# One elementwise product in place of four for the intra-chunk probabilities, with log(dt) moved into the decays' exponent

## The chip, the cores and the metric

The kernel runs on one core of a Trainium2 chip. The metric is the device time of one execution in microseconds; the median of three executions is given. A profile of one further execution shows what each engine did: PE is TensorE (PEld its weight loads), DVE is VectorE, ACT is ScalarE, POOL is GpSimd, SP the sync engine whose queue issues the DMAs.

## The reference

One transformer layer with modulated layer norms around a gated linear attention (32 query heads, 8 key/value heads, D = 128, chunks of 128 tokens) and a gated feed-forward network. Four sequences of 256 tokens, hidden size 512, all in fp32. What the change touches is the attention within a chunk:

```python
dt = jax.nn.softplus(hidden_states @ Win.T + dt_bias)
A = -jnp.exp(A_log_bias)
g = dt * A
...
xc = chunked(v * dt[..., None])
gc = g.transpose(0, 2, 1).reshape(B, H, NC, CHUNK)
G = jnp.cumsum(gc, axis=-1)
scores = jnp.einsum('bhnid,bhnjd->bhnij', qc, kc)
causal = idx[:, None] >= idx[None, :]
decay = jnp.where(causal, jnp.exp(G[..., :, None] - G[..., None, :]), 0.0)
y_intra = jnp.einsum('bhnij,bhnjd->bhnid', scores * decay, xc)
Glast = G[..., -1:]
k_dec = kc * jnp.exp(Glast - G)[..., None]
cstates = jnp.einsum('bhnjd,bhnje->bhnde', k_dec, xc)
```

Each sequence has two chunks, so the state passed on is that of the first chunk alone.

## The kernel before

The work is laid out by hand, engine by engine; each engine has its own list of instructions, and semaphores are the only order between them. Nothing is scheduled at run time.

The 1024 tokens are 8 tiles of 128 (NT), two per sequence. An opening computes the modulation, the first layer norm, dt and the cumulated decays G, and fills the pipeline. Then `groups` runs over the 8 key/value groups g (a hardware loop over 7 of them, and the last one written out), each with its 4 query heads, and over the 8 tiles t. In one step of a tile TensorE makes the scores of tile t for all four heads at once (`scores`, into the PSUM bank ps_s: 128 keys by 4 x 128 queries), the scores against the first chunk's keys (ps_x), projections of q and of the gate for a coming tile, y (`y_product`, ps_y), the output projection (ps_o) and a sum of squares (ps_ss). fp32 products that need it are split into a rounded high part and a low part and take three matmuls (L68 to L70); "hi" and "lo" in the names are these parts.

The elementwise work of a step is spread over ScalarE (exponentials, squares, rounding to the high parts), VectorE (rotation of q and k, products, low parts) and GpSimd (the sine product of q, and `mask`, which adds -1e30 to the future half of the loaded decays). The decays of a sequence come from DRAM: gT_dram holds G by head and token, `load_dec` broadcasts four heads of it to all partitions into dec, `mask` masks it, and `decays` takes the exponential on ScalarE, head by head, with a bias per key, which is minus G of that key. `probabilities` (L1575) then makes prob = scores x dt x decay on VectorE, head by head, because dt is a scalar per key and head:

```python
for h in range(GRP):
    last = nc.vector.scalar_tensor_tensor(
        prob[:, h], ps_s[:, h * P:(h + 1) * P], scal[:, tile, 1, h:h + 1],
        dec[:, tile // 2 % 2, h, tile % 2], ALU.mult, ALU.mult)
```

`tok` holds three numbers per token and head: minus G, dt, and dt x exp(Glast - G), the last for the scores against the first chunk (`cross_probabilities`). `copy_scalars` copies those of a group's four heads and two tiles to `scal`. They are made in the opening: `decay_rates` ends dt's series and writes dt, TensorE's `cumulative` makes the sums, ScalarE writes minus G, `chunk_end` and `state_weight` make the third. The semaphore `chain` counts the steps of this part; `exp_done` counts ScalarE's.

After tile 3 of group 7 TensorE has no projection left; tiles 4 to 7 are written out one by one and interleaved with the second layer norm (stats, xn, hf) and the first FFN products. Tile 4's probabilities release a load of dec on the sync engine, and behind it stands the load of an FFN weight (raw_gu). The residual is added tile by tile in the same stretch, on GpSimd for tiles 0 to 4 (`residual_tile`) and on VectorE for the others.

## Time and profile before

| | |
|---|---|
| median of 3 runs | 1065.32 us |
| lowest, highest | 1064.6, 1066.32 us |
| the profiled execution | 1066.14 us |
| its span in the profile | 1064.4 us |
| TensorE busy | 1030.6 us |
| VectorE busy | 785.5 us |
| ScalarE busy | 707.6 us |
| GpSimd busy | 215.1 us |
| mean granted clock of TensorE | 0.994 |

The span runs from the first to the last instruction of the profile; the execution's own time has 1.74 us around it. TensorE is the fullest engine. Matmuls are pipelined, so its busy time says that it always had work and not how fast it went; the granted clock is a share of full speed. A busy share over the whole span hides that the opening, the group loop, the written-out half group and the FFN have different limits.

### The profile page before, as it was taken

Reading aid. Unit: us, or ns where it says so; the run is one execution under the profiler, and the core shown is the slowest. Engines: PE = TensorE matmul, PEld = TensorE weight load, DVE = VectorE, ACT = ScalarE, POOL = GpSimd, SP = SyncE. Lnnn points to the kernel's source line nnn. Section 1 sums busy time; section 2 is a strip of 40 time slices with the busy share of each in tenths; the row PEclk is TensorE's granted clock in tenths of the full one; section 3 lists DMA queues with packets and bytes.
Section 4 is the critical chain, followed back from the end, with each engine's and each line's share of the span. In section 5 each row is a group of like instructions: output and inputs, shape, how many; then the busy total and the mean of one; then the engine's idle time right before and its main releaser. Section 6 shows DMA issues by size and latency. Waiting matters only on the chain.

```text
span 1064.4 us, 14465 instructions
## 1 busy us (share of the span) xinstructions
PE 1030.6 (97%) x4678; PEld 804.4 (76%) x4678; DVE 785.5 (74%) x1543; ACT 707.6 (66%) x1373; POOL 215.1 (20%) x132
## 2 busy tenths in 40 slices
PE   5989999999999999999999999999999798999998
PEld 3767777777777777777777777777777467888786
DVE  6668887887888888878887887888887885334322
ACT  3457877877788788878877877788777655233300
POOL 2212221211222221112121211212223520000000
PEclk8999999999999999999999999999999999999999
DMA  8432411220131013102411220131032303111011
GB/s 312 139 144 65 129 26 40 79 79 20 39 118 39 20 39 118 39 20 65 126 26 39 79 79 20 39 118 39 20 99 60 99 21 128 60 40 60 20 40 40
DMA packets 37947, 74.09 MB, mean 70 GB/s; under 512 B 3264, under 2 KB 19936, under 8 KB 35616
## 3 DMA queue, kind: packets, MB, share of 16 engines
q1 hardware_dynamic: 37056, 73.30, 21.6%
q10 hardware_dynamic: 864, 0.43, 0.1%
q8 instruction: 16, 0.26, 0.1%
q14 instruction: 11, 0.09, 0.0%
HBM read 69.38 MB, written 2.24 MB: 67 GB/s over the span
## 4 chain that ended last, share of the span: by engine, by line
PE 89%; DVE 3%; DMA 3%; issue 2%; ACT 2%; POOL 1%; SPq 0%; DVEq 0%; ACTq 0%; POOLq 0%
PE ps_q_gt L68 14%; PE ps_q_gt L70 14%; PE ps_q_gt L69 14%; PE ps_ss_o L68 5%; PE ps_ss_o L70 5%; PE ps_ss_o L69 5%; PE ps_s_y L798 5%; PE ps_kv_x L70 3%; PE ps_kv_x L69 3%; PE ps_kv_x L68 3%; PE ps_s_y L807 2%; PE ps_kv_x L821 2%; PE ps_s_y L68 2%; PE ps_s_y L69 2%; PE ps_s_y L70 2%
## 5 line engine op out<-in xcount | busy, mean ns | idle before, releaser
L1861 POOL TENSOR_TENSOR q_sin<-q_sin,cst 128x512 f32<-128x512 f32 x64 | 89.5, 1398 | 304.8 <-ACT q_sin L1001 304.8
L1575 DVE SCALAR_TENSOR_TENSOR prob<-ps_s_y,scal,dec 128x128 f32<-128x128 f32 x252 | 70.8, 343 | 76.7 <-PE ps_s_y L798 76.7
L68 PE MATMUL ps_q_gt<-hT_hi,wq_hi 128*128 128x512 f32 x256 | 124.7, 487 | 1.2 <-DVE q_cos L1385 1.2
L1849 POOL TENSOR_TENSOR dec<-dec,future 128x1024 f32<-128x1024 f32 x31 | 74.4, 2401 | 248.6 <-ACT expg L1020 248.6
L68 PE MATMUL ps_ss_o<-wo_hi,z_hi 128*128 128x512 f32 x260 | 103.7, 399 | 1.6 <-DVE z_lo L63 1.6
L68 PE MATMUL ps_q_gt<-hT_hi,wg_hi 128*128 128x512 f32 x256 | 103.6, 405 | 0.0
L70 PE MATMUL ps_ss_o<-wo_hi,z_lo 128*128 128x512 f32 x260 | 102.5, 394 | 0.0
L69 PE MATMUL ps_ss_o<-wo_lo,z_hi 128*128 128x512 f32 x260 | 102.3, 394 | 0.0
L69 PE MATMUL ps_q_gt<-hT_lo,wg_hi 128*128 128x512 f32 x256 | 101.1, 395 | 0.0
L70 PE MATMUL ps_q_gt<-hT_hi,wg_lo 128*128 128x512 f32 x256 | 100.8, 394 | 0.0
L70 PE MATMUL ps_q_gt<-hT_hi,wq_lo 128*128 128x512 f32 x256 | 100.5, 393 | 0.0
L69 PE MATMUL ps_q_gt<-hT_lo,wq_hi 128*128 128x512 f32 x256 | 99.8, 390 | 0.0
L1030 ACT ACTIVATE dec<-dec,scal 128x128 f32<-128x128 f32 x256 | 81.1, 389 | 1.1 <-DVE dec L1476 1.1
L1042 ACT ACTIVATE sq_parts<-sq_sum 64x512 fp32r<-64x512 f32 x60 | 38.0, 633 | 58.8 <-DVE sq_sum L1594 57.2
L68 PE MATMUL ps_q_gt<-hT_hi,wgu_hi 128*128 128x512 f32 x176 | 70.0, 398 | 4.3 <-DVE raw_q L1730 2.3
L68 PE MATMUL ps_kv_x<-wkv_hi,hT_hi 128*128 128x256 f32 x256 | 73.7, 288 | 0.0
L69 PE MATMUL ps_kv_x<-wkv_lo,hT_hi 128*128 128x256 f32 x256 | 73.2, 286 | 0.0
L70 PE MATMUL ps_kv_x<-wkv_hi,hT_lo 128*128 128x256 f32 x256 | 73.2, 286 | 0.0
L70 PE MATMUL ps_q_gt<-hT_hi,wgu_lo 128*128 128x512 f32 x176 | 69.2, 393 | 0.0
L69 PE MATMUL ps_q_gt<-hT_lo,wgu_hi 128*128 128x512 f32 x176 | 69.1, 393 | 0.0
L68 PEld LDWEIGHTS ps_q_gt<-hT_hi,wq_hi 128*128 128x128 f32 x256 | 48.1, 188 | 25.2 <-issue 15.6
L798 PE MATMUL ps_s_y<-qT,kT 128*128 128x512 f32 x128 | 65.9, 596 | 1.3 <-issue 0.7
(272 smaller groups left out, 2613.1 us busy)
## 6 DMA issues: line engine op xcount, KB each, us to landing
dec<-gT_dram SPq DMA_DIRECT2D x32, 512.0 KB, 5.6
raw_q<-wq_in SPq DMA_DIRECT2D x32, 256.0 KB, 2.7
raw_g<-wg_in SPq DMA_DIRECT2D x32, 256.0 KB, 2.9
raw_o<-wo_in SPq DMA_DIRECT2D x8, 1024.0 KB, 7.0
raw_pair<-wkv_in SPq DMA_DIRECT2D x8, 512.0 KB, 4.5
raw_pair<-wgu_in SPq DMA_DIRECT2D x7, 512.0 KB, 3.3
raw_gu<-wgu_in SPq DMA_DIRECT2D x6, 512.0 KB, 3.3
x<-x_in SPq DMA_DIRECT2D x2, 1024.0 KB, 9.9
```

The costliest lines, as they stand in the source:

```text
L68: pe.matmul(out, w_hi, x_hi, start=first, stop=False)
L69: pe.matmul(out, w_hi, x_lo, start=False, stop=False)
L70: return pe.matmul(out, w_lo, x_hi, start=False, stop=last)
L798: nc.tensor.matmul(ps_s.rearrange("p (h i) -> p h i", h=GRP), kT[:, b % 2, c * P:(c + 1) * P], qT[:, half, :, rows_of(t)], start=True, sto ...
L807: nc.tensor.matmul(ps_y, v[:, b % 2], cross[:].rearrange("p h i -> p (h i)"), start=True, stop=False)
L821: nc.tensor.matmul(ps_x.rearrange("p (h i) -> p h i", h=GRP), kT[:, b % 2, 0:P], qT[:, half, :, rows_of(t + 1)], start=True, stop=True).th ...
L1030: last = nc.scalar.activation(cell, cell, ACT.Exp, bias=scal[:, bn * CPB + c, 0, h:h + 1])
L1042: nc.scalar.activation(sq_parts[0:64], sq_sum[:], ACT.Copy).then_inc(sqhi_done, 1)
L1575: last = nc.vector.scalar_tensor_tensor(prob[:, h], ps_s[:, h * P:(h + 1) * P], scal[:, tile, 1, h:h + 1], dec[:, tile // 2 % 2, h, tile % ...
L1849: nc.gpsimd.tensor_tensor(cells, cells, future[:].unsqueeze(1).broadcast_to([P, GRP * CPB, CHUNK]), ALU.add).then_inc(mask_done, 1)
L1861: nc.gpsimd.tensor_tensor(q2, q2, sinT, ALU.mult).then_inc(qsin_done, 1)
```

## The change

dt is no longer multiplied onto the scores. Its logarithm is added to the exponent's bias, so that the decay's exponential gives dt x decay, and the scores need one product with no scalar, for all four heads in one instruction. dt is kept above 1e-20 for the logarithm. In the opening ScalarE takes the logarithm of dt (zs2, into zq), and VectorE adds it to minus G (`decay_bias`) after `chunk_end` has read minus G. tok and scal hold two numbers instead of three.

```diff
--- before.py
+++ after.py
@@ -28,6 +28,7 @@
 LANE = 32
 EXP_CAP = 1e18
 MASKED = -1e30
+DT_FLOOR = 1e-20
 POOL_TILES = 5
 FIRST_W = 2
 W_ORDER = list(range(IT)) + list(range(FIRST_W))
@@ -46,7 +47,7 @@
 CHAIN_SQUARE = CHAIN_ABS + 4
 CHAIN_G = CHAIN_SQUARE + 1 + len(SERIES) + 4
 CHAIN_DIFF = CHAIN_G + 1
-CHAIN_END = CHAIN_DIFF + 1
+CHAIN_END = CHAIN_DIFF + 2
 GUARD_END = 4
 
 SA, CA, GA, SB, CB, GB = range(6)
@@ -87,7 +88,7 @@
         x1 = sb("x1", [P, NT, HID])
         hT_hi = sb("hT_hi", [P, KT, B * L], F32R, "right")
         hT_lo = sb("hT_lo", [P, KT, B * L], F32R, "right")
-        tok = sb("tok", [P, NT, 3, H])
+        tok = sb("tok", [P, NT, 2, H])
         modT = sb("modT", [P, 4, KT, B])
         gnorm = sb("gnorm", [P, 1])
         raw_pair = sb("raw_pair", [P, KT, 2 * P])
@@ -224,7 +225,7 @@
         dec = sb("dec", [P, 2, GRP, CPB, CHUNK])
         kT = sb("kT", [P, 2, CPB * CHUNK])
         expg = sb("expg", [P, GRP, CHUNK])
-        scal = sb("scal", [P, NT, 3, GRP])
+        scal = sb("scal", [P, NT, 2, GRP])
 
         kr = sb("kr", [P, CPB, D])
         v = sb("v", [P, 2, D])
@@ -1116,6 +1117,8 @@
             sigmoid(0, -3)
             copy_rows(5)
             swap(0, -2)
+            act.wait_ge(chain, CHAIN_G - 1)
+            nc.scalar.activation(zq, zs2, ACT.Ln).then_inc(exp_done, 1)
             copy_gT(0)
             act.wait_ge(cum_ready, 1)
             nc.scalar.activation(tok[:, :, 0], ps_z, ACT.Copy, scale=-1.0).then_inc(exp_done, 1)
@@ -1447,26 +1450,31 @@
             def decay_rates():
 
                 nc.vector.scalar_tensor_tensor(zq, zq, 1.0, zs, ALU.add, ALU.mult).then_inc(chain, 1)
-                nc.vector.tensor_scalar(z1, z1, 0.0, None, ALU.max).then_inc(chain, 1)
+                nc.vector.tensor_scalar(z1, z1, DT_FLOOR, None, ALU.max).then_inc(chain, 1)
                 dve.wait_ge(chain, CHAIN_G - 2)
-                nc.vector.scalar_tensor_tensor(tok[:, :, 1], zq, 2.0, z1, ALU.mult, ALU.add)\
+                nc.vector.scalar_tensor_tensor(zs2, zq, 2.0, z1, ALU.mult, ALU.add)\
                     .then_inc(chain, 1)
                 dve.wait_ge(chain, CHAIN_G - 1)
                 dve.wait_ge(rate_done, 1)
-                nc.vector.scalar_tensor_tensor(gdec, tok[:, :, 1], -1.0,
+                nc.vector.scalar_tensor_tensor(gdec, zs2, -1.0,
                                                rate.unsqueeze(1).broadcast_to([P, NT, H]),
                                                ALU.mult, ALU.mult).then_inc(chain, 1)
 
             def chunk_end():
 
                 dve.wait_ge(cum_ready, 1)
-                dve.wait_ge(exp_done, 2)
+                dve.wait_ge(exp_done, 3)
                 nc.vector.tensor_tensor(zs, ps_glast, tok[:, :, 0], ALU.add).then_inc(chain, 1)
 
+            def decay_bias():
+
+                dve.wait_ge(chain, CHAIN_DIFF)
+                nc.vector.tensor_tensor(tok[:, :, 0], tok[:, :, 0], zq, ALU.add).then_inc(chain, 1)
+
             def state_weight():
 
-                dve.wait_ge(exp_done, 3)
-                nc.vector.tensor_tensor(tok[:, :, 2], zs, tok[:, :, 1], ALU.mult).then_inc(chain, 1)
+                dve.wait_ge(exp_done, 4)
+                nc.vector.tensor_tensor(tok[:, :, 1], zs, zs2, ALU.mult).then_inc(chain, 1)
 
             def first_mask():
 
@@ -1554,6 +1562,7 @@
             rotate_q_cos(0, -2)
             rotate_q_add(0, -2)
             chunk_end()
+            decay_bias()
             cap(0, -2)
             state_weight()
             copy_scalars(0, -1, True)
@@ -1571,11 +1580,8 @@
                 tile = t % NT
                 dve.wait_ge(s_ready, g * 8 + (t + 1))
                 dve.wait_ge(dec_done, g * 8 + (t + 1))
-                for h in range(GRP):
-                    last = nc.vector.scalar_tensor_tensor(
-                        prob[:, h], ps_s[:, h * P:(h + 1) * P], scal[:, tile, 1, h:h + 1],
-                        dec[:, tile // 2 % 2, h, tile % 2], ALU.mult, ALU.mult)
-                last.then_inc(prob_done, 1)
+                nc.vector.tensor_tensor(prob[:], ps_s.rearrange("p (h i) -> p h i", h=GRP),
+                                        dec[:, tile // 2 % 2, :, tile % 2], ALU.mult).then_inc(prob_done, 1)
 
             def cross_probabilities(g, t):
 
@@ -1584,7 +1590,7 @@
                 dve.wait_ge(expg_done, g * 4 + (b + 1))
                 for h in range(GRP):
                     last = nc.vector.scalar_tensor_tensor(
-                        cross[:, h], ps_x[:, h * P:(h + 1) * P], scal[:, t, 2, h:h + 1],
+                        cross[:, h], ps_x[:, h * P:(h + 1) * P], scal[:, t, 1, h:h + 1],
                         expg[:, h], ALU.mult, ALU.mult)
                 last.then_inc(cross_done, 1)
```

On VectorE in the opening, where the last number of tok and the bias are made (raw_o is the storage of the series' arrays zs, zs2 and zq; ps_ss_o holds Glast), the rows before are:

```order
L1393 TENSOR_TENSOR qT<-q_cos,q_sin 128x512
L1464 TENSOR_TENSOR raw_o<-ps_ss_o,tok 128x256
L1399 TENSOR_SCALAR sig<-sig 128x512
L1469 TENSOR_TENSOR tok<-raw_o,tok 128x8x32
L1356 COPY scal<-tok 128x24
```

and of the change, at the same place:

```order
L1396 TENSOR_TENSOR qT<-q_cos,q_sin 128x512
L1467 TENSOR_TENSOR raw_o<-ps_ss_o,tok 128x256
L1472 TENSOR_TENSOR tok<-tok,raw_o 128x8x32
L1402 TENSOR_SCALAR sig<-sig 128x512
L1477 TENSOR_TENSOR tok<-raw_o 128x8x32
L1359 COPY scal<-tok 128x16
```

One sum stands between `chunk_end` and the cap of sig, and the copy to scal has 16 columns instead of 24.

On ScalarE in the opening, around the copies of G out of PSUM (the rows that write prob and rms are the two copies of gT), the rows before are:

```order
L1000 ACTIVATE q_sin<-ps_q_gt 64x512
L1001 ACTIVATE q_sin<-ps_q_gt 64x512
L1072 ACTIVATE prob<-ps_kv_x 32x512
L1121 ACTIVATE tok<-ps_ss_o 128x8x32
L1072 ACTIVATE rms<-ps_ss_o 32x512
```

and of the change:

```order
L1001 ACTIVATE q_sin<-ps_q_gt 64x512
L1002 ACTIVATE q_sin<-ps_q_gt 64x512
L1121 ACTIVATE raw_o<-raw_o 128x256
L1073 ACTIVATE prob<-ps_kv_x 32x512
L1124 ACTIVATE tok<-ps_ss_o 128x8x32
L1073 ACTIVATE rms<-ps_ss_o 32x512
```

The logarithm is the new row ahead of the first copy of gT.

On VectorE in the written-out half of group 7, from the gated y of tile 4 to the low part of tile 5's probabilities, the rows before are:

```order
L1661 TENSOR_TENSOR z<-ps_s_y,sg 128x512
L1691 TENSOR_SCALAR var<-mv 128x2
L1575 SCALAR_TENSOR_TENSOR prob<-ps_s_y,scal,dec 128x128 x4
L1678 TENSOR_TENSOR x<-ps_ss_o,raw_o 128x512
L1586 SCALAR_TENSOR_TENSOR cross<-ps_kv_x,scal,expg 128x128 x4
L63 TENSOR_TENSOR prob_lo<-prob,prob_hi 128x512
```

and of the change:

```order
L1667 TENSOR_TENSOR z<-ps_s_y,sg 128x512
L1697 TENSOR_SCALAR var<-mv 128x2
L1583 TENSOR_TENSOR prob<-ps_s_y,dec 128x512
L1684 TENSOR_TENSOR x<-ps_ss_o,raw_o 128x512
L1592 SCALAR_TENSOR_TENSOR cross<-ps_kv_x,scal,expg 128x128 x4
L64 TENSOR_TENSOR prob_lo<-prob,prob_hi 128x512
```

Four instructions of 128 columns have become one of 512, at the same place; the cross product keeps its four. It is so at all 64 tiles. On TensorE, GpSimd and the sync engine only line numbers differ.

## Rows read from the trace of the kernel before

**Rows 1.** The page, busy time of each engine

```profile
PE 1030.6 (97%) x4678; PEld 804.4 (76%) x4678; DVE 785.5 (74%) x1543; ACT 707.6 (66%) x1373; POOL 215.1 (20%) x132
```

**Rows 2.** Windows: length, busy us (count) of PE PEld DVE ACT POOL, clock, DMA

```profile
300.00:500.00 200.00, 200.00 (x914) 156.69 (x913) 168.07 (x341) 159.66 (x312) 45.87 (x26) 1.00 0.19 58
840.00:860.00 20.00, 16.44 (x61) 9.46 (x62) 19.70 (x35) 12.15 (x29) 10.23 (x6) 1.00 0.10 31
```

**Rows 3.** VectorE by line and form: busy us, mean ns, idle before

```profile
L1575 DVE SCALAR_TENSOR_TENSOR prob<-ps_s_y,scal,dec 128x128 f32<-128x128 f32 x252 | 70.8, 343 | 76.7 <-PE ps_s_y L798 76.7
```

**Rows 4.** One line: duration ns min/median/max, first and last start

```profile
L1601 DVE TENSOR_TENSOR z<-ps_s_y,sg x60: 672/674/683, 85.2 to 825.7; 128x512 f32<-128x512 f32 x60
```

**Rows 5.** Timeline of the opening: start us, length us, instruction, idle before

```profile
61.56 0.43 DVE L1452 SCALAR_TENSOR_TENSOR tok<-raw_o 128x256 f32<-128x256 f32 x1
...
63.62 0.59 ACT L1072 ACTIVATE prob<-ps_kv_x 32x512 f32<-32x512 f32 x1 [1.34 <-PE ps_kv_x L733]
...
69.11 0.41 ACT L1125 ACTIVATE raw_o<-raw_o 128x256 f32<-128x256 f32 x1
...
69.25 0.43 DVE L1399 TENSOR_SCALAR sig<-sig 128x512 f32<-128x512 f32 x1 [2.13 <-ACT sig L1005]
```

**Rows 6.** Timeline at tile 3 of group 7

```profile
815.24 1.13 DVE L1575 SCALAR_TENSOR_TENSOR prob<-ps_s_y,scal,dec 128x128 f32<-128x128 f32 x4 [2.80 <-PE ps_s_y L798]
...
815.32 0.63 ACT L1150 ACTIVATE rms<-rms 128x512 f32<-128x512 f32 x1
...
817.00 0.63 ACT L1167 ACTIVATE z_hi<-z 128x512 fp32r<-128x512 f32 x1
...
818.24 2.40 POOL L1849 TENSOR_TENSOR dec<-dec,future 128x1024 f32<-128x1024 f32 x1 [9.82 <-ACT expg L1020]
...
825.13 0.69 DVE L1393 TENSOR_TENSOR qT<-q_cos,q_sin 128x512 f32<-128x512 f32 x1 [2.51 <-POOL q_sin L1861]
...
827.28 0.47 PE L829 MATMUL ps_ss_o<-sq_parts,ones_r 128*128 128x512 f32 x1 [2.03 <-DVE sq_parts L63]
```

**Rows 7.** The chain that ended last, from tile 4's probabilities

```profile
828.65 1.14 DVE prob L1575 x4
...
829.81 0.37 SPq L511 DMA_DIRECT2D dec<-gT_dram  x1
...
830.22 8.19 DMA raw_gu<-wgu_in
...
838.43 1.06 ACT wgu_hi L1215
```

**Rows 8.** Timeline at tile 5

```profile
837.03 1.12 DVE L1575 SCALAR_TENSOR_TENSOR prob<-ps_s_y,scal,dec 128x128 f32<-128x128 f32 x4
...
838.66 1.11 DVE L1586 SCALAR_TENSOR_TENSOR cross<-ps_kv_x,scal,expg 128x128 f32<-128x128 f32 x4
...
839.92 1.10 PE L807 MATMUL ps_s_y<-cross,v 128*128 128x512 f32 x2 [1.53 <-DVE cross L1586]
...
841.85 2.36 POOL L1849 TENSOR_TENSOR dec<-dec,future 128x1024 f32<-128x1024 f32 x1 [1.70 <-ACT expg L1020]
...
842.41 2.08 DVE L1378 TENSOR_TENSOR kr<-q_cos 128x256 f32<-128x256 f32 x1
```

**Rows 9.** Timeline, z_lo of tile 5 and GpSimd's hT_lo

```profile
848.71 0.68 DVE L63 TENSOR_TENSOR z_lo<-z,z_hi 128x512 fp32r<-128x512 f32 x1
...
848.80 2.85 POOL L63 TENSOR_TENSOR hT_lo<-hf,hT_hi 128x1024 fp32r<-128x1024 f32 x1 [2.10 <-DVE hT_hi L58]
...
849.53 0.48 PE L68 MATMUL ps_ss_o<-wo_hi,z_hi 128*128 128x512 f32 x1 [1.22 <-DVE z_lo L63]
```

**Rows 10.** Timeline at tile 6

```profile
852.91 1.11 DVE L1575 SCALAR_TENSOR_TENSOR prob<-ps_s_y,scal,dec 128x128 f32<-128x128 f32 x4
...
854.08 1.12 PE L798 MATMUL ps_s_y<-qT,kT 128*128 128x512 f32 x2 [0.54 <-DVE prob L1575]
...
857.32 0.47 PE L68 MATMUL ps_ss_o<-wo_hi,z_hi 128*128 128x512 f32 x1 [0.40 <-DVE z_lo L63]
```

## Prediction

> **What bounds the kernel now.** I read the page's busy shares first, then a table of windows, then the stretches where TensorE is not full. TensorE is busy for 97% of the span [rows 1]. In the group loop that share is no average: from 300 to 500 us it is busy for 200.00 us of 200, VectorE for 168.07 [rows 2]. VectorE, ScalarE and GpSimd always finish ahead there, and VectorE itself waits 76.7 us in all for the scores that TensorE makes [rows 3]. The loop (with the first half of the last group, up to some 825 us [rows 4]) therefore ends when TensorE has issued its matmuls, and an instruction taken from VectorE there moves nothing. The picture turns in the last group, where projections no longer cover the small engines: from 840 to 860 us VectorE is busy for 19.70 us of 20 and TensorE for 16.44 [rows 2]. Here the end is set by chains of VectorE, ScalarE and GpSimd, and here alone four tiles of the changed product (tiles 3 to 6 of group 7) can be on the path.
>
> **The product itself.** Four scalar_tensor_tensor of 128x128, 343 ns each, overlap a little: a tile takes 1.11 to 1.13 us from the first start to the last end [rows 3, 6, 8, 10]. The new instruction is one tensor_tensor of 128x512 with one operand in PSUM and one in SBUF at a stride. The trace has the same form: z<-ps_s_y,sg, 672 to 683 ns in 60 cases [rows 4]. I take 0.67 us, so a tile's probabilities are ready 1.12 - 0.67 = 0.45 us sooner. The bounds are wide: it can't be quicker than one of the old 128-column pieces, 0.34 us [rows 3], which would gain 0.78 per tile, and not slower than the four together, which would gain nothing. I keep 0.67, since size, operands and layout are those of the row. Over 64 tiles VectorE loses 64 x 0.45 = 28.8 us of work, nearly all of it hidden.
>
> The rows show 674 ns for 512 elements and 343 ns for 128 [rows 3, 4], so most of the small instruction is a fixed cost. The Trainium skill, "VectorE: DVE Perf Modes", section "The TRN2 errata — SBUF-src ops pay a fixed extra latency per instruction", gives (N + 151)/0.96 ns for an fp32 tensor_tensor, which is 691 ns at N = 512. As an estimate from that page the gain per tile is 0.43 us instead of 0.45 and the sum below is 0.04 us smaller; that section's direction, one large tile instead of many small ones, agrees with the trace.
>
> **What is added in the opening.** ScalarE gets a logarithm of 128x256 behind a wait for dt and ahead of the copy of gT. dt is written at 61.56 + 0.43 = 61.99 us, and the copy of gT begins at 63.62 after 1.34 us of idleness, waiting for TensorE [rows 5]. The nearest duration is the exponential of 128x256, 0.41 us [rows 5]. It ends near 62.7, ahead of the copy: cost nothing, cover 1.34 us. Without that cover it would be 0.41 us on the path to the decays' load. The logarithm stands in a chain that already uses Ln and Exp by turns on ScalarE, and the order of instructions shows no further table load. VectorE gets a sum of 128x256 (0.43 us, as dt's own instruction of that size) behind a wait for the instruction ahead of it; behind it stands the cap of sig, which now waits 2.13 us for ScalarE [rows 5], so this too costs nothing. The copy of the scalars shrinks from 24 to 16 columns, 32 times under cover. The decays' exponentials keep their number and shape; only the value of their bias changes.
>
> **Tile 3 (the last one with a projection).** Its product starts at 815.24 and would end at 815.92 instead of 816.37. The normalised z behind it also needs rms, which ScalarE finishes at 815.32 + 0.63 = 815.95. So z can start near 816.0 and end near 816.7, and ScalarE's z_hi, now at 817.00, starts near 816.7: the gain is 0.30 us, not 0.45 [rows 6]. Behind z_hi on ScalarE stands expg, which GpSimd's mask waits for (818.24). GpSimd then does two residual instructions and the sine product that VectorE's qT waits 2.51 us for; qT, z and the squares' split release TensorE at 827.28 after 2.03 us of idleness [rows 6]. All of it shifts by 0.30 us.
>
> **Tiles 4 and 5.** They lie on two branches side by side. Tile 4's product, 828.65 plus 1.14 us, releases the sync engine, which loads dec and then raw_gu; that load lands 8.19 us later and ScalarE's wgu_hi at 838.43 waits for it [rows 7]. Behind wgu_hi are prob_hi of tile 5, rms, expg and with them the mask on GpSimd at 841.85 and VectorE's kr at 842.41 [rows 8]. The other branch is VectorE's own: tile 5's product at 837.03, then cross at 838.66, which TensorE waits 1.53 us for [rows 8]. The first branch gains 0.45 through tile 4, the second 0.45 through tile 5; the two meet again at kr and y. So together they give 0.45 us once.
>
> **Tile 6.** From 852.91 its product holds TensorE's scores of tile 7 (0.54 us of idleness) and, through z, z_hi and z_lo, the output product at 857.32 (0.40 us more) [rows 10]. A gain of 0.45 shows there in full. Tile 7's product is followed by nothing that TensorE waits for, and from 857.32 on TensorE is full until the FFN.
>
> **Sum.** 0.30 + 0.45 + 0.45 = 1.20 us. The profiled execution took 1066.14 us (its span is 1064.4), so 1064.94; it lies 0.82 us above the median of the three runs, 1065.32. Against that median the changed kernel comes to **1064.1 us**, 0.11% less. A change below 0.2% (2.1 us) is about what a measurement of this kernel can't tell from none.
>
> **Rivals.**
> - *Nothing reaches the end* (1065.0): the tail waits for something else at the same moment. For it: kr at 842.41 is held by GpSimd's mask (2.08 us, where 128x256 takes 0.43 in [rows 5]), and both follow a DMA of 8.19 us [rows 7, 8] whose landing may not move by 0.45 us. Against it: its issue is released by tile 4's product itself. Gain 0 to 0.6, so 0.3.
> - *VectorE falls behind GpSimd once more* (slower). VectorE's z_lo starts at 848.71 and GpSimd's hT_lo, 2.85 us long, at 848.80; TensorE starts at 849.53 as soon as z_lo is done [rows 9]. If z_lo came more than 0.09 us later relative to hT_lo it would wait until 851.65, and the output product would start 2.9 us later. The idleness behind it, 0.54 + 0.40 us [rows 10], takes up 0.9; 2.0 remain, less the 0.75 gained before: 1.2 us slower than before, 1066.5. Against it: both are released by the same cast on VectorE, and a uniform shift keeps their order.
> - *A hold disappears* (faster by more): kr escapes the mask and ends at 842.84 instead of 844.49, 1.65 us more, 2.85 in all: 1062.5. It needs kr 0.56 us earlier relative to the mask [rows 8]; both follow ScalarE's prob_hi, which speaks against it.
> - *VectorE is the bound after all*: 28.8 us less, 1036.5. The 200.00 of 200 in [rows 2] excludes it nearly.
>
> The new product could itself become liable to such holds. Two-SBUF-input instructions are the ones seen held (kr, 2.08 us [rows 8]), the form with a PSUM operand took 683 ns at most [rows 4]. The Trainium skill, "SBUF — State Buffer", section "Who interferes with whom", says the same: a VectorE instruction with at most one SBUF input, outside the two-port modes, does not contend with GpSimd. By that rule and by the rows the new product stays at 0.67 us.
>
> **Chances.** Forecast 0.62; nothing reaches the end 0.18; slower by a hold 0.07; a hold disappears 0.11; VectorE the bound 0.02. Faster by over 0.2% are the last two and the lower edge of the first, 0.15; slower by over 0.2% needs a second hold beside the first, 0.03; the rest, 0.82, is within. The range runs from 1062.4, which takes in the vanished hold, to 1066.0, which takes in no effect and 0.7 us of scatter of a median of runs that spread over 1064.6 to 1066.3.
>
> **What the profile after would show.** prob as 64 instructions near 0.67 us and VectorE's busy time lower by some 28 us at an unchanged loop; the logarithm before 63.6 us with TensorE's next steps where they were; TensorE's idleness near 827, 840 and 854 us shorter by 0.3, 0.45 and 0.45. Wrong would be: a product near 1.1 us, a TensorE that enters the group loop later than before, a raw_gu load that lands no sooner, or an instruction of VectorE in 838 to 858 us that is held longer than now.

## The result, and the profile after

| | before | after |
|---|---|---|
| median of 13 runs each, side by side | 1065.03 us (1062.77 to 1067.86) | 1061.21 us (1059.71 to 1063.89) |
| ratio after / before, 95% interval | | 0.9961 (0.9952 to 0.9971) |
| profiled execution, its span | 1066.14 us, 1064.4 us | 1062.45 us, 1060.5 us |

The change made the kernel 3.8 us faster. The forecast was 1064.1 us, 1.2 us less than the median then known, in a range from 1062.4 to 1066.0, with a chance of 0.82 for a change of less than 0.2% either way. It was wrong: the time lies below the range.

The page of the changed kernel, busy time of each engine, to be laid beside [rows 1]:

```profile
PE 1027.9 (97%) x4678; PEld 805.9 (76%) x4678; DVE 759.2 (72%) x1352; ACT 705.5 (67%) x1374; POOL 215.2 (20%) x132
```

VectorE has 26.3 us less work. But TensorE too is busy for 2.7 us less, with the same 4678 matmuls, and no edit touches one of them. The same windows as in [rows 2] and the product by line and form, as in [rows 3]:

```profile
300.00:500.00 200.00, 200.00 (x916) 157.19 (x916) 162.32 (x295) 159.92 (x314) 45.84 (x26) 1.00 0.19 58
840.00:860.00 20.00, 17.75 (x63) 10.67 (x64) 19.14 (x32) 10.26 (x25) 8.57 (x4) 1.00 0.08 27
```

```profile
L1583 DVE TENSOR_TENSOR prob<-ps_s_y,dec 128x512 f32<-128x512 f32 x63 | 43.5, 691 | 85.2 <-PE ps_s_y L799 84.5
```

TensorE is still busy for 200.00 us of 200, and its count is 916 where it was 914. The loop is as full as before, and such a count alone says little, as the two windows cut the steps at different places. How much faster TensorE runs is read from the starts of the scores, which mark where each tile begins. This is the timeline of TensorE before (start, length), the first scores of all, two tiles in the middle of the loop, and tiles 3 to 7 of the last group:

```profile
76.20 1.12 PE L798 MATMUL ps_s_y<-qT,kT 128*128 128x512 f32 x2 [0.21 <-issue]
...
400.80 1.02 PE L798 MATMUL ps_s_y<-qT,kT 128*128 128x512 f32 x2
...
414.62 1.02 PE L798 MATMUL ps_s_y<-qT,kT 128*128 128x512 f32 x2
...
425.75 0.59 PE L798 MATMUL ps_s_y<-qT,kT 128*128 128x512 f32 x1
...
814.19 1.02 PE L798 MATMUL ps_s_y<-qT,kT 128*128 128x512 f32 x2
...
827.59 1.02 PE L798 MATMUL ps_s_y<-qT,kT 128*128 128x512 f32 x2
...
832.88 1.02 PE L798 MATMUL ps_s_y<-qT,kT 128*128 128x512 f32 x2
...
845.50 1.10 PE L798 MATMUL ps_s_y<-qT,kT 128*128 128x512 f32 x2 [0.52 <-issue]
```

and the same of the changed kernel:

```profile
76.40 1.12 PE L799 MATMUL ps_s_y<-qT,kT 128*128 128x512 f32 x2 [0.20 <-issue]
...
399.40 1.02 PE L799 MATMUL ps_s_y<-qT,kT 128*128 128x512 f32 x2
...
413.11 1.02 PE L799 MATMUL ps_s_y<-qT,kT 128*128 128x512 f32 x2
...
424.24 0.59 PE L799 MATMUL ps_s_y<-qT,kT 128*128 128x512 f32 x1
...
810.58 1.02 PE L799 MATMUL ps_s_y<-qT,kT 128*128 128x512 f32 x2
...
823.76 1.02 PE L799 MATMUL ps_s_y<-qT,kT 128*128 128x512 f32 x2
...
829.04 1.02 PE L799 MATMUL ps_s_y<-qT,kT 128*128 128x512 f32 x2
...
840.88 1.10 PE L799 MATMUL ps_s_y<-qT,kT 128*128 128x512 f32 x2 [0.52 <-issue]
...
849.02 1.12 PE L799 MATMUL ps_s_y<-qT,kT 128*128 128x512 f32 x2
```

Tile 7's scores before are the 854.08 of [rows 10]. Three numbers follow, which every experiment below is measured by:

- the *even step*, from a tile of even number to the next: 13.82 us before, 13.71 after. The odd step (414.62 to 425.75) is 11.13 us in both.
- the *loop*, from the first scores to tile 3 of the last group: 737.99 us before, 734.18 after, so 3.81 us less. 30 even steps at 0.11 are 3.3 of them; most of the rest is that the first even step of each of the first seven groups took 13.85 to 13.93 before, and the last even step of all 13.94.
- the *tail*, from there to tile 7's scores: 39.89 us before, 38.44 after, 1.45 us less, where 1.20 was forecast.

So the bigger part of the gain stands where the forecast had nothing.

Inside an even step the 0.11 us lie between its output product and its projections. Before, the first matmul of the output product, the first of the gate's projection 12 matmuls later, and the first of kv's after 12 more:

```profile
405.97 0.40 PE L68 MATMUL ps_ss_o<-wo_hi,z_hi 128*128 128x512 f32 x1
...
408.76 0.40 PE L68 MATMUL ps_q_gt<-hT_hi,wg_hi 128*128 128x512 f32 x1
...
411.52 0.28 PE L68 MATMUL ps_kv_x<-wkv_hi,hT_hi 128*128 128x256 f32 x1
```

and after:

```profile
404.56 0.39 PE L69 MATMUL ps_ss_o<-wo_hi,z_hi 128*128 128x512 f32 x1
...
407.28 0.39 PE L69 MATMUL ps_q_gt<-hT_hi,wg_hi 128*128 128x512 f32 x1
...
410.00 0.28 PE L69 MATMUL ps_kv_x<-wkv_hi,hT_hi 128*128 128x256 f32 x1
```

24 matmuls took 5.55 us (231 ns each) and now take 5.44 us (227 ns each), at a granted clock of 1.00, the level of 2.4 GHz, in both. No row in either loop says that TensorE waited. A few nanoseconds per matmul appear in no list of waits; only the distance between starts shows them.

### The profile page after: what moved, and what is told of

Same layout as the page of the kernel before. It is cut to its first block, busy times and chain, and to the rows that moved or that the text cites. A ratio compares the mean times of both kernels' runs of the same rounds, so it can differ in the third digit from the quotient of the medians.

```text
span 1060.5 us, 14275 instructions
## 1 busy us (share of the span) xinstructions
PE 1027.9 (97%) x4678; PEld 805.9 (76%) x4678; DVE 759.2 (72%) x1352; ACT 705.5 (67%) x1374; POOL 215.2 (20%) x132
## 4 chain that ended last, share of the span: by engine, by line
PE 92%; DVE 3%; ACT 2%; issue 1%; DMA 1%; POOL 0%; SPq 0%; DVEq 0%; ACTq 0%; POOLq 0%
PE ps_q_gt L69 15%; PE ps_q_gt L71 15%; PE ps_q_gt L70 15%; PE ps_ss_o L69 6%; PE ps_ss_o L71 6%; PE ps_ss_o L70 6%; PE ps_s_y L799 5%; PE ps_kv_x L71 3%; PE ps_kv_x L70 3%; PE ps_kv_x L69 3%; PE ps_s_y L808 2%; PE ps_kv_x L822 2%; PE ps_s_y L69 2%; PE ps_s_y L71 2%; PE ps_s_y L70 2%; PE ps_ss_o L830 1%
## 5 line engine op out<-in xcount | busy, mean ns | idle before, releaser
L1583 DVE TENSOR_TENSOR prob<-ps_s_y,dec 128x512 f32<-128x512 f32 x63 | 43.5, 691 | 85.2 <-PE ps_s_y L799 84.5
```

What stands on the lines that cost most here:

```text
L1583: nc.vector.tensor_tensor(prob[:], ps_s.rearrange("p (h i) -> p h i", h=GRP), dec[:, tile // 2 % 2, :, tile % 2], ALU.mult).then_inc(prob_ ...
```

## The experiments

The theories ahead of them: **(P)** the place of the buffers. tok and scal are a third smaller, so every buffer allocated behind them lies lower in SBUF, and TensorE's matmuls run closer for it. **(Q)** VectorE's shorter product lets TensorE run closer. Each kernel is told by where z_hi starts, modulo 256 bytes (worked out from the order and sizes of the allocations: byte 160352 before, 159200 after). wo_hi, wo_lo, hT_hi and hT_lo, allocated from the other side, start at 224 modulo 256 in all of them. The even step is the median of the kernel's 30; step, loop and tail come from one profiled execution of each kernel.

| kernel | z_hi mod 256 | product | even step | loop | tail | ratio to before (95%) |
|---|---|---|---|---|---|---|
| before | 96 | old | 13.82 | 737.99 | 39.89 | 1 |
| after | 224 | one | 13.71 | 734.18 | 38.44 | 0.9961 (0.9952–0.9971) |
| e1_four_small | 224 | four short | 13.71 | 734.25 | 38.79 | 0.9959 (0.9946–0.9972) |
| e2_tail_only | 224 | one in the tail | 13.71 | 734.24 | 38.44 | 0.9953 (0.9940–0.9966) |
| e3_loop_only | 224 | one in the loop | 13.71 | 734.16 | 38.78 | 0.9968 (0.9955–0.9980) |
| e4_before_late_wait | 96 | old | 13.82 | 737.68 | 39.51 | 0.9993 (0.9983–1.0003) |
| e5_after_wide | 96 | one | 13.82 | 737.50 | 38.43 | 0.9996 (0.9987–1.0005) |
| e6_after_ptr | 224 | old form | 13.71 | 735.53 | 39.51 | 0.9989 (0.9978–1.0001) |
| e7_before_shift | 96 | old | 13.82 | 738.34 | 41.38 | 1.0007 (0.9997–1.0016) |
| e8_after_late_wait | 224 | one | 13.71 | 734.14 | 38.42 | 0.9966 (0.9953–0.9979) |
| e9_scal3 | 96 | one | 13.82 | 737.50 | 38.44 | 1.0004 (0.9989–1.0018) |
| e10_wide_tok | 224 | one | 13.72 | 734.20 | 38.45 | 0.9957 (0.9940–0.9974) |
| e11_gap_kr | 96 | one | 13.82 | 737.47 | 38.49 | 1.0001 (0.9987–1.0015) |
| e12_gap_sig | 224 | one | 13.71 | 733.80 | 38.51 | 0.9956 (0.9941–0.9972) |
| e13_before_swap | 224 | old | 13.71 | 735.79 | 41.36 | 0.9996 (0.9985–1.0007) |
| e14_gap_sq | 96 | one | 13.76 | 735.65 | 38.43 | 1063.56 us, one run |
| e15_gap_prob_hi | 96 | one | 13.78 | 736.74 | 38.44 | 1065.51 us, one run |
| e16_gap_z_hi | 96 | one | 13.82 | 737.96 | 39.62 | 1066.49 us, one run |
| e17_only_z | 224 | one | 13.72 | 734.61 | 38.43 | 0.9968 (0.9950–0.9985) |
| e18_gap384 | 96 | one | 13.82 | 737.49 | 40.80 | 1.0001 (0.9989–1.0013) |

**Is it the merging?** e1 keeps the logarithm but makes the product in four pieces again, e2 merges it for tiles 4 to 7 of the last group only, e3 everywhere but there.

```diff
-                nc.vector.tensor_tensor(prob[:], ps_s.rearrange("p (h i) -> p h i", h=GRP),
-                                        dec[:, tile // 2 % 2, :, tile % 2], ALU.mult).then_inc(prob_done, 1)
+                for h in range(GRP):
+                    last = nc.vector.tensor_tensor(prob[:, h], ps_s[:, h * P:(h + 1) * P],
+                                                   dec[:, tile // 2 % 2, h, tile % 2], ALU.mult)
+                last.then_inc(prob_done, 1)
```

> The changed kernel, but the product of a tile again in four pieces of 128 columns, now plain tensor_tensor without the scalar; log(dt) stays in the bias. It is the logarithm's part alone. Every theory that puts the gain on the shorter product expects the time of the kernel before, 1065 us within 0.5, even steps of the loop of 13.82 us and the product's four pieces in about 1.1 us. If the gain came from the logarithm's side (values, addresses, opening) it would keep the 1061 us of the changed kernel and even steps of 13.71 us.

> The merged product only for tiles 4 to 7 of group 7, four pieces everywhere else. The forecast's account (the whole gain lies in the tail) expects the full gain, about 1061 us. The theory that most of it lies in the loop expects even steps of 13.82 us as before, the tail as in the changed kernel, so some 1.2 us less than before: 1063.8 us.

> The merged product everywhere but for tiles 4 to 7 of group 7, which have four pieces. The theory that most of the gain lies in the loop expects even steps of 13.71 us instead of 13.82, 31 of them, and so 3.4 to 3.8 us less than before: 1061.5 us. The forecast's account expects 0.3 us less than before, 1064.7 us.

The three have the short loop alike, so the merging is not its cause. In VectorE's groups by form of e1 the small piece without a scalar operand takes 282 ns, where the old one with its scalar from scal took 343 [rows 3]:

```profile
L1584 DVE TENSOR_TENSOR prob<-ps_s_y,dec 128x128 f32<-128x128 f32 x252 | 55.6, 282 | 83.4 <-PE ps_s_y L799 82.3
```

In the tail the merging gives 0.35 us (38.79 to 38.44). What the shorter piece gives has to be read beside e6 below, which has e1's places and the old piece: 0.72 us (39.51 to 38.79).

**Is it the wait for z_lo?** z_lo was ready only 0.53 us ahead of the output product in an even step, so I suspected a wait too short to be listed. e4 is the kernel before with that wait behind the eight matmuls that don't read z_lo:

```diff
                 pe.wait_ge(zhi_done, g * 8 + (t + 1))
-                pe.wait_ge(zlo_done, g * 8 + (t + 1))
...
-                    last = three_products(nc.tensor, ps_o, z_hi[:, h], z_lo[:, h],
-                                          wo_hi[:, h], wo_lo[:, h], h == 0, h == GRP - 1)
+                    nc.tensor.matmul(ps_o, z_hi[:, h], wo_hi[:, h], start=h == 0, stop=False)
+                    nc.tensor.matmul(ps_o, z_hi[:, h], wo_lo[:, h], start=False, stop=False)
+                pe.wait_ge(zlo_done, g * 8 + (t + 1))
+                for h in range(GRP):
+                    last = nc.tensor.matmul(ps_o, z_lo[:, h], wo_hi[:, h], start=False, stop=h == GRP - 1)
```

> The kernel before with its four products; only TensorE's wait for z_lo in the output product moves from ahead of its 12 matmuls to ahead of the last four, which are now those that read z_lo (the order of the sum over the products changes, nothing else). Theory of the late wait: in the kernel before z_lo is ready only 0.5 us ahead of the first matmul of the output product at even tiles, and from there 20 matmuls run 233 ns apart instead of 227. With z_lo waited for 1.8 us later the spacing should be 227 to 230 ns there, even steps near 13.72 us and the time 2.5 to 3.8 us under before, 1061.5 to 1062.5 us, with VectorE unchanged. Rival, VectorE's work or ports slow TensorE: no change, 13.82 us and 1065 us. Rival, the load of dec released earlier by the product: no change either.

13.82 us again: not the wait. e8 puts the same edit on the changed kernel, as a candidate for a faster one.

> The changed kernel, with TensorE's wait for z_lo moved behind the eight matmuls of the output product that read z_hi alone. In the kernel before this shortened the step of tile 5 by 0.39 us (12.62 to 12.23) and left the loop alone. Expected here: 0.2 to 0.5 us in the tail, even steps as in the changed kernel (13.71), about 1060.9 us.

It missed: the tail kept its length to 0.02 us (in e4 it was 0.38 shorter, but by the landing of a load, as the part on the tail below shows), and nothing was won; no other kernel of the table is faster than the changed one beyond its interval either.

**Place or product?** e5 is the changed kernel with tok and scal as wide as before; e6 the changed kernel with the old form of the product; e7 the kernel before with kr and v in tok's place.

```diff
-        tok = sb("tok", [P, NT, 2, H])
+        tok = sb("tok", [P, NT, 3, H])
-        scal = sb("scal", [P, NT, 2, GRP])
+        scal = sb("scal", [P, NT, 3, GRP])
```

> The changed kernel with its one product and its logarithm, but tok and scal three columns wide as before (the third unused), so that every buffer behind tok has its old place in SBUF again. Theory P (the smaller tok and scal shift the buffers that TensorE reads, and its matmuls run closer): the even steps of the group loop are 13.82 us again, the loop gives its 3.8 us back, about 1064.7 us. Theory Q (VectorE's shorter product itself lets TensorE run closer): the even steps stay at 13.71 us, about 1061.3 us.

```diff
+                for h in range(GRP):
+                    last = nc.vector.scalar_tensor_tensor(
+                        prob[:, h], ps_s[:, h * P:(h + 1) * P], ones[:, 0:1].bitcast(F32),
+                        dec[:, tile // 2 % 2, h, tile % 2], ALU.mult, ALU.mult)
```

> The changed kernel, but the product is again four scalar_tensor_tensor of 128x128 with a scalar operand read from memory (a column of ones, so nothing changes in the result), about 343 ns each; the layout is that of the changed kernel. Theory P: even steps 13.71 us, tail steps near 13.4, 5.3, 12.6, 8.6 us as before, so about 1062.6 us. Theory Q: even steps 13.82 us, about 1066 us.

```diff
-        tok = sb("tok", [P, NT, 3, H])
+        kr = sb("kr", [P, CPB, D])
+        v = sb("v", [P, 2, D])
...
+        tok = sb("tok", [P, NT, 3, H])
         sig = sb("sig", [P, HALF])
```

> The kernel before, instruction for instruction, but kr and v (2048 bytes) stand at tok's place and tok (3072 bytes) between z_lo and sig, so that all buffers from wq_hi to z_lo lie 1024 bytes lower, nearly as in the changed kernel. Theory P: even steps 13.71 us with the old product, about 1061.5 us. Theory Q: 13.82 us, no difference to the kernel before (1065).

e5 and e6 decide for P as far as the even step goes: the new product in the old places has 13.82 us, the old form in the new places has 13.71. The time at the end agrees with neither alone: e5 gains nothing clear of its interval, nor does e6, where P expected 1062.6 us (its median was 1064.49). Why the place alone is not enough is read from e13 below. e7 missed: 1024 bytes lower is not enough. That pointed to scal's 128.

**Which bytes, which buffer?** e9 widens scal alone, e10 tok alone. e11 and e12 put 1152 unused bytes ahead of kr or of sig, e14 to e16 put 128 ahead of sq_parts, prob_hi or z_hi, e18 puts 384 ahead of kr, e17 is e9 with 128 ahead of z_hi. The diff of e16 stands for all of these:

```diff
+        gap = sb("gap", [P, 32])
         z_hi, z_lo = sb("z_hi", [P, GRP, CHUNK], F32R), sb("z_lo", [P, GRP, CHUNK], F32R)
```

> The changed kernel with scal three columns wide again (the third unused), tok two: every buffer from modT to the end lies 1024 bytes lower than before, instead of 1024 up to scal and 1152 behind it. If the 1024 bytes of tok are what TensorE's closer matmuls need, the even steps are 13.71 us (1061.3 us). If the 128 bytes of scal are, they are 13.82 us (1064.9 us).

> The changed kernel with tok three columns wide again and scal two: up to scal every buffer has its old place, behind it all lie 128 bytes lower. The mirror of the run with scal wide: 13.71 us and 1061.3 us if the 128 bytes are what counts, 13.82 us and 1064.9 us if the 1024 are, or if both are needed.

> The changed kernel with 1152 unused bytes ahead of kr: modT to scal (wq, wg, raw_q, raw_g, qT, sg, dec, kT, expg) lie 1024 bytes lower, all behind them in their old places. If the weights' and dec's places count, even steps 13.71 us (1061.3 us); if those of kr to ones do, 13.82 us (1064.9 us). By the earlier run that shifted the kernel before, where the first group was lower by 1024 too and the steps stayed at 13.82, the second is likelier.

> The changed kernel with 1152 unused bytes ahead of sig: all up to z_lo as in the changed kernel, sig, q_cos, q_sin, ones and future in their old places. Even steps 13.71 us (1061.3 us) if the places of kr to z_lo count, 13.82 us (1064.9 us) if those of sig to ones do.

The 128 bytes count and the 1024 do not; the place matters for a buffer from kr to z_lo. e13 gives the old kernel the same offset by nothing but an exchange of two allocations:

```diff
-        scal = sb("scal", [P, NT, 3, GRP])
+        future = sb("future", [P, CHUNK])
...
-        future = sb("future", [P, CHUNK])
+        scal = sb("scal", [P, NT, 3, GRP])
```

> The kernel before, instruction for instruction; only scal (384 bytes) and future (512 bytes) have changed places, so kr to ones lie 128 bytes higher than before, and nothing else moves. If the place of kr to z_lo modulo 256 is what counts, the even steps are 13.71 us in the old kernel too and the time is 1061.5 us; if only a place 128 bytes lower helps, or the product is needed after all, 13.82 us and 1065.3 us.

> The changed kernel with 128 unused bytes ahead of sq_parts: kr, v, v_hi, v_lo, cross, prob and z as in the changed kernel, sq_parts to z_lo and all behind them moved back by 128 bytes (their old places but for tok's 1024). Even steps 13.71 us if a buffer from kr to z counts, 13.82 us if one from sq_parts to z_lo does; between the two if both do.

> The same with the 128 bytes ahead of prob_hi: only prob_hi, prob_lo, rms, z_hi, z_lo and what is behind them move back. 13.82 us if one of these counts, 13.71 us if it is one ahead.

> The same with the 128 bytes ahead of z_hi: only z_hi, z_lo and what is behind them move back. The output product reads z_hi and z_lo, and its matmuls are where the spacing differs (232 against 227 ns), so I expect this to be the one: 13.82 us. If not, 13.71 us.

> The slow placing of e9_scal3 (kr to rms all a multiple of 1024 bytes from their old places) with 128 unused bytes ahead of z_hi, so that of the buffers from kr on only z_hi, z_lo and those behind them (which e12_gap_sig showed not to count) are off by 128. Taking the 128 bytes from z_hi and z_lo alone gave all of the loop's gain back (e16_gap_z_hi). If they are enough alone, the even steps are 13.71 us and the time 1061.3 us; if the gain hangs on how z_hi and z_lo stand to other buffers, on something between, 13.75 to 13.82 us.

> The changed kernel with 384 unused bytes ahead of kr: kr and all behind it lie 768 bytes lower than before, a multiple of 256 and not of 512. If places count modulo 256, this is the old placing and the even steps are 13.82 us (1065.3 us); if modulo 512 or more, it may be 13.71 us or anything else.

TensorE's timeline of e16, where only z_hi, z_lo and what is behind them were moved back,

```profile
400.29 1.02 PE L800 MATMUL ps_s_y<-qT,kT 128*128 128x512 f32 x2
...
414.11 1.02 PE L800 MATMUL ps_s_y<-qT,kT 128*128 128x512 f32 x2
```

and of e17, where of kr to z_lo only these two stand at the new offset:

```profile
401.24 1.02 PE L800 MATMUL ps_s_y<-qT,kT 128*128 128x512 f32 x2
...
414.96 1.02 PE L800 MATMUL ps_s_y<-qT,kT 128*128 128x512 f32 x2
```

13.82 and 13.72 us: z_hi and z_lo at the new offset are needed, and alone they give 3.38 of the loop's 3.81 us (737.99 to 734.61). They are what the output product reads, and its 12 matmuls in an even step (from its first to the gate's first, median over the middle of the loop) took 2.72 us in every kernel with z_hi at 224 and 2.78 to 2.80 in every one with z_hi at 96, e14 to e16 among them. The place seems to count modulo 256 bytes, as far as the offsets tried show it: 128 lower (e10) and 128 higher (e13) give the closer matmuls, 768 lower (e18) and 1024 lower (e9) do not. In the kernels with the closer matmuls z_hi starts at the same place modulo 256 as wo_hi, the other operand; that this is the reason is an argument, not shown. Three things say that there is more to it. The gate's projection, whose operands start at 224 modulo 256 in every kernel, changes its distance too (230 to 227 ns, 2.76 to 2.72 us). In e15 and e14, where prob_hi or sq_parts and all behind them were moved back together with z_hi, it keeps its 2.72 us, and 0.04 and 0.06 us of the 0.11 stay gained; with kr and all behind it (e11) none do. And in the odd steps the same output product took 2.74 to 2.75 us where it took 2.77 to 2.78 before, but starts later by about as much (5.19 us into its step for 5.15), so that the step keeps its 11.13 us. Why stays open.

**Why is e13 not faster?** It has the short even steps and gained 2.20 us in the loop, but 9 of its 29 odd steps took 11.16 to 11.25 us instead of 11.13, and 10 in e6; the last even step took 14.05 us for 13.74. The timeline of e13 at the end of such a step (it began at 438.98):

```profile
449.08 0.69 DVE L63 TENSOR_TENSOR sq_parts<-sq_sum,sq_parts 64x512 fp32r<-64x512 f32 x1
...
449.91 0.47 PE L829 MATMUL ps_ss_o<-sq_parts,ones_r 128*128 128x512 f32 x1
...
450.22 0.59 PE L798 MATMUL ps_s_y<-qT,kT 128*128 128x512 f32 x1
```

sq_parts starts 10.10 us into the step and ends at 449.77; TensorE was due at about 449.88 and starts the sum of squares at 449.91, 0.14 us after the end of sq_parts (as in the tail of the changed kernel, 823.31 to 823.45), and the scores come 0.31 us later, not 0.23 as in the steps of 11.13 us. In the kernel before the same instruction started 9.80 us into its step, in the changed one 9.46 (447.41 in the step from 437.95). With TensorE 0.11 us quicker, VectorE with its old product has become what it waits for now and then. So the shorter product does reach the loop: 735.79 to 734.18 is 1.6 us, while with the old places it gave 0.49 (e5), nearly all of it at the groups' first steps and the last even step, which take 13.82 us in e5 but for the very first. The two effects don't add: 2.20 by the place alone, 0.49 by the product alone, 3.81 together.

e13 also lost 1.47 us in the tail (41.36 for 39.89), e7 1.49, and against the changed kernel e18 lost 2.36 and e16 1.18. Of its 2.20 us in the loop e13 so keeps 0.7 at tile 7's scores. In e16 the loss can be read. Its xn of the normalisation and GpSimd's mask:

```profile
839.36 3.15 DVE L1707 TENSOR_SCALAR xn<-x,mv,rstd 128x512 f32<-128x512 f32 x2
```

```profile
839.88 2.35 POOL L1856 TENSOR_TENSOR dec<-dec,future 128x1024 f32<-128x1024 f32 x1 [0.99 <-ACT expg L1022]
```

and in the changed kernel the same two:

```profile
836.37 0.99 DVE L1706 TENSOR_SCALAR xn<-x,mv,rstd 128x512 f32<-128x512 f32 x2
```

```profile
837.10 2.48 POOL L1855 TENSOR_TENSOR dec<-dec,future 128x1024 f32<-128x1024 f32 x1 [1.21 <-ACT expg L1021]
```

With the mask 0.73 us behind xn's start both of its instructions got through; with 0.52 the second was held until the mask ended at 842.23, 2.2 us. The mask came sooner because the load of raw_gu had landed sooner: wgu_hi started 7.55 us after the load's issue here, 7.74 in the changed kernel, 7.87 in e5 and 8.21 in the kernel before. A tail read from one execution so holds this landing too, and e16's loss need not come from z_hi's place. The Trainium skill, "SBUF — State Buffer", section "Who interferes with whom", states that a VectorE instruction in a two-port mode and a GpSimd instruction block one another wholly, the first to issue having the ports. The 3.15 us beside 0.99 agree with a whole block; which of the two issued first the rows can't tell, as e16's held instruction has a start 0.06 us ahead of the mask's.

## Why the prediction was wrong, point by point

**The product's size: right.** 0.67 us was taken from [rows 4], 691 ns on the mean were measured. The Trainium skill's formula ("VectorE: DVE Perf Modes", section "The TRN2 errata — SBUF-src ops pay a fixed extra latency per instruction"), quoted ahead of the result, gave 691 as an estimate, and for 128 columns gives an estimate of 291 where e1 measured 282. VectorE lost 26.3 us of work; 28.8 were forecast.

**The opening: right.** The timeline of ScalarE and VectorE there, to be laid beside [rows 5]:

```profile
62.51 0.42 ACT L1121 ACTIVATE raw_o<-raw_o 128x256 f32<-128x256 f32 x1
...
63.83 0.59 ACT L1073 ACTIVATE prob<-ps_kv_x 32x512 f32<-32x512 f32 x1 [0.90 <-PE ps_kv_x L734]
```

```profile
67.36 0.42 DVE L1472 TENSOR_TENSOR tok<-tok,raw_o 128x256 f32<-128x256 f32 x1
...
69.46 0.43 DVE L1402 TENSOR_SCALAR sig<-sig 128x512 f32<-128x512 f32 x1 [1.67 <-ACT sig L1006]
```

The logarithm took 0.42 us of the idleness ahead of the copy of gT, 0.90 us of it are left; the extra sum ends 1.67 us before ScalarE's sig lets VectorE go on. The first scores came at 76.40 instead of 76.20; over the 16 kernels with the new opening they lie between 74.76 and 78.04 (mean 76.53), over the four with the old one between 76.20 and 76.86 (mean 76.60). So the opening shows no cost, but one below half a microsecond would not stand out of this scatter.

**"An instruction taken from VectorE there moves nothing", and the loop ends when TensorE has issued its matmuls: this step failed.** Its premise was nearly sound: with the matmuls as they were the shorter product moves the loop by only 0.49 us (e5). What failed is that the matmuls' own duration was taken as given. 231 ns became 227 in 24 matmuls of each even step, by the 128 bytes that scal lost, an edit that the prediction named ("the copy of the scalars shrinks") and looked at for its copy alone. Then, with TensorE quicker, VectorE's product counted after all. The rival "VectorE is the bound after all" was given 0.02 by the 200.00 of 200 us; with e6 and e13 beside the changed kernel it holds for 1.3 to 1.6 us, because a bound with 0.1 us of slack in a step is none any more when the step shrinks by 0.1.

**The tail: 1.20 forecast, 1.45 measured.** By the scores' rows: tile 3's step 13.40 to 13.18, 0.22 for 0.30; tiles 4 and 5 5.29 and 12.62 to 5.28 and 11.84, 0.79 for 0.45; tile 6 8.58 to 8.14, 0.44 for 0.45. The rows of the changed kernel there, to be laid beside [rows 6 to 8] and [rows 10]:

```profile
823.45 0.47 PE L830 MATMUL ps_ss_o<-sq_parts,ones_r 128*128 128x512 f32 x1 [1.81 <-DVE sq_parts L64]
...
824.82 0.69 DVE L1583 TENSOR_TENSOR prob<-ps_s_y,dec 128x512 f32<-128x512 f32 x1 [0.79 <-PE ps_s_y L799]
...
833.69 1.06 ACT L1218 ACTIVATE wgu_hi<-raw_gu 128x1024 fp32r<-128x1024 f32 x1
...
835.67 1.10 PE L808 MATMUL ps_s_y<-cross,v 128*128 128x512 f32 x2 [1.12 <-DVE cross L1592]
...
838.12 1.74 DVE L1381 TENSOR_TENSOR kr<-q_cos 128x256 f32<-128x256 f32 x1
```

The middle term was mis-sized. From tile 4's product to wgu_hi it was 9.78 us [rows 7] and is 8.87: 0.45 by the product and the rest by the load of raw_gu; and kr's hold shrank from 2.08 to 1.74 us. That the load's part is not the product's work is seen in e6, which has the old form: its load too landed early, and wgu_hi starts 7.69 us after its issue at 828.57,

```profile
836.26 1.06 ACT L1218 ACTIVATE wgu_hi<-raw_gu 128x1024 fp32r<-128x1024 f32 x1 [0.33 <-DMA raw_gu<-wgu_in]
```

and tile 5's step took 12.24 us for 12.62, so 0.38 less, with the other steps as before; in e4, the old product in the old places, it is 7.62 and 12.23. Over the other 19 profiled executions these were 7.55 to 7.94 us, and the 8.21 of the kernel before is the late one. So 0.38 of the tail's 1.45 is the chance of one execution and not the change. From e6 to the changed kernel the tail shrinks by 1.07 us; that is the product's part, beside a forecast of 1.20. Of the holds, the prediction called instructions with two SBUF inputs the ones seen held; the kernel before already had an xn, with one such input, that took 2.62 us beside GpSimd's hT_lo (at 849.31). The hold neither vanished nor was there a second one; by e16 a shift of 0.2 us between mask and xn would have brought one, and cost 1.2 us.

**From the tail to the end: a part was given back.** Tile 7's scores came 5.06 us earlier (854.08 to 849.02), the span is 3.9 us shorter. Where TensorE goes on with the feed-forward part, the changed kernel is still 5.20 us ahead; 14 matmuls later it is 3.62. Before,

```profile
892.26 0.47 PE L68 MATMUL ps_q_gt<-hT_hi,wgu_hi 128*128 128x512 f32 x1 [2.26 <-DVE raw_q L1730]
...
895.56 0.39 PE L70 MATMUL ps_q_gt<-hT_hi,wgu_lo 128*128 128x512 f32 x1
```

and after:

```profile
887.06 0.77 PE L69 MATMUL ps_q_gt<-hT_hi,wgu_hi 128*128 128x512 f32 x1 [2.26 <-DVE raw_q L1736]
...
891.94 0.39 PE L71 MATMUL ps_q_gt<-hT_hi,wgu_lo 128*128 128x512 f32 x1
```

The windows (as [rows 2]; the last number but two is the granted clock) before,

```profile
885.00:890.00 5.00, 5.00 (x24) 3.70 (x23) 4.31 (x8) 4.77 (x13) 0.00 (x0) 1.00 0.97 362
890.00:895.00 5.00, 2.74 (x13) 2.29 (x13) 3.33 (x5) 2.46 (x5) 0.00 (x0) 1.00 0.12 25
```

and after:

```profile
885.00:890.00 5.00, 2.94 (x7) 2.39 (x8) 3.33 (x5) 2.46 (x5) 0.00 (x0) 0.70 0.18 45
890.00:895.00 5.00, 5.00 (x22) 4.09 (x22) 0.56 (x2) 1.22 (x2) 0.00 (x0) 0.95 0.15 60
```

In both TensorE had been idle for 2.26 us. Before, the clock stayed at 1.00; after, it was 0.70 on the mean of these 5 us, so at 1.2 GHz for a part of them, and 0.95 in the next. Another stretch at 1.2 GHz follows near 990 us in both. Over the profiled executions of all 20 kernels, the time from this restart to the end of the span goes by the number of such stretches in it: 170.4 us with none (e7), 171.8 to 172.1 with one (before, e5, e6, e14, e18), 173.4 to 173.7 with two (after and the other 13), so some 1.5 us for each. TensorE's idleness ahead of the restart was 2.23 to 2.28 us in all of them; what decides on the stretch is not shown. In the profiled pair the clock so accounts for all that was given back.

For the runs without a profile only the mean clock is known. Over 109 runs of the kernel before, taken beside the experiments, the ones with a mean clock of 0.998 took 1064.91 us on the mean and those with 0.994 took 1066.85. The kernels in the new places with a short product (e1, e2, e3, e8, e10, e12) had 0.9946 to 0.9955 on the mean, 0.0007 to 0.0021 less than the kernel before beside them; by those two means (0.49 us for 0.001) that is 0.3 to 1.0 us, as an estimate. The product alone (e5, e9, e11) has 1.9 us less in loop and tail together and came out at 0.9996, 1.0004 and 1.0001. Of it 0.38 is the late load of the one execution before, and the same estimate takes back 0.3, 0.8 and 0.9 us; the rest, 0.7 to 1.2 us, lies within or about the width of their intervals, and whether anything else takes it stays open.

So the product alone shows no difference in the time that is clear of its interval, nor does the place alone (0.9996 in e13, 0.9989 in e6), and the two together show 3.8 us. At tile 7's scores the changed kernel has 5.26 us less in loop and tail, 4.9 without the late load, and 3.81 of them are the loop's, for which the forecast had nothing.

## What to carry to other kernels

An edit that changes a buffer's size moves every buffer allocated behind it, and where a kernel is bound by TensorE at full clock some of its matmuls may come out 2% closer or wider for it; so compare with the sizes padded as before ahead of crediting the edit, and look at starts of matmuls, not at waits. Once the bounding engine runs closer, the margins of the engines behind it have to be read again: here 0.1 us in a step made VectorE's product count. And a gain in front of a stretch where TensorE stands idle need not arrive at the end.

## What was unexpected of the hardware

- The distance of TensorE's 128x512 matmuls at the same granted clock of 1.00 was 231 or 227 ns, with z_hi and z_lo starting at 96 or at 224 modulo 256 bytes, over 24 matmuls of every even step, 3.3 us over the loop.
- A 128x128 product of a PSUM operand and an SBUF one took 282 ns; with a scalar per partition read from memory 343 to 345 ns, whether that came from scal or from a column of ones (e6, 344 ns).
- In the tail a shift of 0.2 us between GpSimd's mask and VectorE's xn turned 0.99 us into 3.15.
- Behind the same 2.2 to 2.3 us of idleness, TensorE went on at a granted clock of 1.00 in some executions and at 1.2 GHz for a stretch in others; such a stretch cost some 1.5 us.
